# Softmax's tiles in PSUM, the bias one entry ahead, and the low parts of g on GpSimd

### Which function is being tuned?

```python
# x is (8, 512, 2048): eight entries, each with one of eight adapters
Bx = jnp.einsum('bni,bri->bnr', x, B[adapter_ids])
y = jnp.einsum('bnr,bor->bno', Bx, A[adapter_ids])
xf = y.reshape(-1, H)
routing = softmax(xf @ gate_w.T, axis=1)          # 8 experts
in_scale = routing @ in_channel_scale
out_scale = routing @ out_channel_scale
out = xf * in_scale @ sign(weight).T * out_scale + bias
return x + out
```

### What was edited?

The softmax's `ex` (exponentials) and `rd` (rest) move from SBUF to a free part of the PSUM bank of the logits, and the routing is computed a second time into PSUM (`rtp`), from which its bf16 parts are split. GpSimd adds the bias to the next entry's rows instead of the current one's, group by group as they have been transposed. GpSimd also subtracts the high part of g to make the low part in the loop; ahead of the loop VectorE still does.

```diff
--- before.py
+++ after.py
@@ -110,11 +110,9 @@
         adapter = sb("adapter", [1, NB], I32)
         isnew = sb("is_new", [1, NB], I32)
         mx = sb("logit_max", [P, T], F32)
-        ex = sb("exps", [P, T, E], F32)
         sm = sb("exp_sum", [P, T], F32)
         rs = sb("exp_sum_inv", [P, T], F32)
         rt = sb("routing", [P, T, E], F32)
-        rd = sb("routing_rest", [P, T, E], F32)
         rparts = sb("routing_parts", [P, T, PARTS, PARTS, E], BF16)
         pn = sb("p_rows", [P, T, R, E], F32)
 
@@ -135,6 +133,9 @@
         psM2 = [psM[:], psPre[:, NPRE - 1]]
         psB = [*psM2, psT[:, 0], psT[:, 1]]
         acc = psA[:, 0:T * BW].rearrange("p (t w) -> p t w", t=T)
+
+        spare = [psA[:, T * BW + i * T * E:T * BW + (i + 1) * T * E].rearrange("p (t e) -> p t e", t=T) for i in range(3)]
+        ex, rtp, rd = spare
         psR = psT[:, 0, 0:QW // 2].bitcast(BF16).rearrange("p (t n) -> p t n", t=T)
         psMax = psPre[:, 1, 0:P]
         psR0 = psOs[:, 0:QW // 2].bitcast(BF16).rearrange("p (t n) -> p t n", t=T)
@@ -422,28 +423,63 @@
                         pool.wait_ge(bc_ok, 2)
                         take_weights(a01[0], 0)
                         take_weights(a01[1], 1)
+            def add_bias(par, q):
+                for t in range(T):
+                    xs = xb[:, par, t, q * QW:(q + 1) * QW]
+                    nc.gpsimd.tensor_tensor(xs, xs, biasb[:, q * QW:(q + 1) * QW], ALU.add).then_inc(xbias_ok, 1)
+
             pool.wait_ge(bias_in, 16)
+            for q in range(Q):
+
+                pool.wait_ge(xtr_done, CQ * (q + 1))
+                add_bias(0, q)
 
             def body(k, ahead, ahead2):
                 if ahead2:
                     a = adapter_of(k.at(1, 2))
-                for s in range(UN):
-                    q, t = divmod(s, T)
-                    if s == 0:
-                        pool.wait_ge(xtr_done, k.at(UN, UN))
-                    xs = xb[:, k.par, t, q * QW:(q + 1) * QW]
-                    nc.gpsimd.tensor_tensor(xs, xs, biasb[:, q * QW:(q + 1) * QW], ALU.add).then_inc(xbias_ok, 1)
-                    if ahead2 and s == TAKE:
-
-
-                        pool.wait_ge(oscale_ok, k.at(UN, 2))
-                        take_weights(a, k.par)
-                    if ahead2 and s in GSLOT:
-                        grp = GSLOT[s]
-                        pool.wait_ge(glow_ok, k.at(Q, 2 * Q + grp - 1))
-                        if grp == 0:
-                            scale_for(a, k.at(1, 3), k.at(Q, 2 * Q))
-                        g_full(a, grp)
+
+                def next_g(grp):
+                    if not ahead2:
+                        return
+                    if grp == 0:
+
+                        pool.wait_ge(glow_ok, 2 * Q)
+                        scale_for(a, k.at(1, 3), k.at(Q, 2 * Q))
+                    g_full(a, grp)
+
+                def next_low(grp):
+                    if not ahead2:
+                        return
+                    sl = slice(grp * CQ, (grp + 1) * CQ)
+                    pool.wait_ge(ghigh_ok, k.at(Q, 2 * Q + grp + 1))
+                    nc.gpsimd.tensor_tensor(g[:, k.par, 1, sl, :], gtmp[:, grp % 2], g[:, k.par, 0, sl, :],
+                                            ALU.subtract).then_inc(glow_ok, 1)
+                    if grp + 2 < Q:
+
+                        pool.wait_ge(glow_ok, k.at(Q, 2 * Q + grp + 1))
+
+                def next_bias(q):
+                    if not ahead:
+                        return
+                    pool.wait_ge(xtr_done, k.at(C, C + CQ * (q + 1)))
+                    add_bias(1 - k.par, q)
+
+                next_g(0)
+                next_g(1)
+                next_bias(0)
+                next_low(0)
+                next_g(2)
+                next_low(1)
+                next_g(3)
+                next_bias(1)
+                next_low(2)
+                next_bias(2)
+                next_low(3)
+                if ahead2:
+
+                    pool.wait_ge(oscale_ok, k.at(UN, 2))
+                    take_weights(a, k.par)
+                next_bias(3)
                 if not ahead:
                     pool.wait_ge(xbias_ok, k.at(UN, UN))
                     for q in range(Q):
@@ -677,7 +713,7 @@
                 V.tensor_copy(bc[:, n * HALF:(n + 1) * HALF, :, R:BW],
                               psM2[n].rearrange("p (c a e) -> p c a e", c=HALF, a=NA)).then_inc(bc_ok, 1)
 
-            CH = 8
+            CH = 9
 
             def softmax(b, op):
 
@@ -705,25 +741,27 @@
                     V.reciprocal(rs[:], sm[:]).then_inc(chain, 1)
                 if op == "routing":
                     after(3)
-                    V.tensor_tensor(rt[:], ex[:], rs[:].unsqueeze(2).broadcast_to([P, T, E]),
-                                    ALU.mult).then_inc(chain, 1)
+
+                    V.tensor_tensor(rt[:], ex[:], rs[:].unsqueeze(2).broadcast_to([P, T, E]), ALU.mult).then_inc(chain, 1)
+                    V.tensor_tensor(rtp[:], ex[:], rs[:].unsqueeze(2).broadcast_to([P, T, E]), ALU.mult).then_inc(chain, 1)
                 if op == "rows":
                     after(4)
                     V.tensor_tensor(pn[:], bx.unsqueeze(3).broadcast_to([P, T, R, E]),
                                     rt[:].unsqueeze(2).broadcast_to([P, T, R, E]), ALU.mult).then_inc(rp_ok, 1)
                 if op == "part 0":
-                    parts(0, rt).then_inc(chain, 1)
+                    after(5)
+                    parts(0, rtp).then_inc(chain, 1)
                 if op == "rest 0":
-                    after(5)
-                    V.tensor_tensor(rd[:], rt[:], rparts[:, :, 0, 0, :], ALU.subtract).then_inc(chain, 1)
+                    after(6)
+                    V.tensor_tensor(rd[:], rtp[:], rparts[:, :, 0, 0, :], ALU.subtract).then_inc(chain, 1)
                 if op == "part 1":
-                    after(6)
+                    after(7)
                     parts(1, rd).then_inc(chain, 1)
                 if op == "rest 1":
-                    after(7)
+                    after(8)
                     V.tensor_tensor(rd[:], rd[:], rparts[:, :, 1, 0, :], ALU.subtract).then_inc(chain, 1)
                 if op == "part 2":
-                    after(8)
+                    after(9)
                     parts(2, rd).then_inc(rp_ok, 1)
 
             for w in range(3, WT):
@@ -761,9 +799,6 @@
                         softmax(nxt, op)
                     if s >= 1:
                         add_tile(s - 1)
-                    if ahead2 and s - 2 in GSLOT:
-                        grp = GSLOT[s - 2]
-                        g_low(k.par, grp, k.at(Q, 2 * Q + grp + 1))
                     for op in second:
                         softmax(nxt, op)
                 add_tile(UN - 1)
```

### What does the profiler show before the change?

The page is one execution under the profiler, slowest core; times in us unless marked ns, Lnnn a source line. Parts: engine busy times, 40 slices in busy tenths (PEclk is TensorE's granted clock), DMA queues, the critical chain, the costliest instruction groups (busy, mean ns, idle before and its releaser), DMA issues.

```text
span 449.6 us, 7080 instructions
## 1 busy us (share of the span) xinstructions
PE 393.4 (88%) x2134; PEld 208.3 (46%) x2135; DVE 263.6 (59%) x443; ACT 211.7 (47%) x355; POOL 221.9 (49%) x205
## 2 busy tenths in 40 slices
PE   0879999999599999898699999888699999897794
PEld 0766666544244445454344544454344454442331
DVE  5754533477944365378934473479834475459785
ACT  1567864566334333565333524565343433562342
POOL 3360205339903990049905980069706995029522
PEclk9999999999999999999999999999999999998698
DMA  7999976316464343445463254446473244622256
GB/s 262 411 412 412 412 287 232 145 68 213 173 206 155 125 186 108 175 186 190 183 223 151 93 187 168 150 158 228 154 262 100 89 185 158 217 95 93 109 208 244
DMA packets 40942, 87.79 MB, mean 195 GB/s; under 512 B 4698, under 2 KB 5850, under 8 KB 38618
## 3 DMA queue, kind: packets, MB, share of 16 engines
q1 hardware_dynamic: 40922, 87.53, 53.3%
HBM read 53.67 MB, written 33.55 MB: 194 GB/s over the span
## 4 chain that ended last, share of the span: by engine, by line
PE 64%; issue 9%; DVE 9%; ACT 6%; DMA 5%; POOL 4%; SPq 1%; ACTq 1%; DVEq 0%
PE ps_m L810 21%; PE ps_pre L962 16%; PE ps_x_T L787 9%; PE ps_p_T L796 7%; DMA x_rows<-in_L_ffn_weight_dram 5%; PE ps_oscale L960 4%; POOL x_rows L435 4%; ACT scaled L544 3%; DVE x_rows L750 3%; DVE ps_pre L759 2%; PE ps_pre L810 2%; ACT x_T L466 1%; PE ps_pre L830 1%; PE ps_p_T L804 1%; PE ps_oscale L830 1%
## 5 line engine op out<-in xcount | busy, mean ns | idle before, releaser
L435 POOL TENSOR_TENSOR x_rows<-x_rows,bias_rows 128x512 f32<-128x512 f32 x128 | 162.5, 1301 | 42.8 <-PE ps_x_T L787 42.8
L759 DVE TENSOR_TENSOR ps_pre<-ps_pre,scaled 128x512 f32<-128x512 f32 x124 | 86.4, 697 | 142.0 <-ACT scaled L544 99.4
L962 PE MATMUL ps_pre<-m_rows,p_T 128*128 128x512 f32 x256 | 135.9, 612 | 22.5 <-DVE x_rows L750 22.2
L466 ACT ACTIVATE x_T<-ps_x_T 128x512 f32<-128x512 f32 x128 | 74.8, 596 | 130.5 <-PE ps_x_T L787 111.5
L402 POOL TENSOR_TENSOR g_full<-a_cols,in_scale_entry 128x512 f32<-128x512 f32 x32 | 42.5, 1331 | 149.4 <-DVE g_parts L621 147.9
L810 PE MATMUL ps_m<-sign_w_T,g_parts 128*128 128x512 f16 x448 | 103.7, 379 | 3.3 <-ACT scaled L544 3.3
L544 ACT ACTIVATE scaled<-ps_oscale 128x512 f32<-128x512 f32 x128 | 76.2, 596 | 31.3 <-PE ps_oscale L960 30.4
L787 PEld LDWEIGHTS ps_x_T<-ident,x_rows 128*128 128x128 f32 x512 | 60.5, 140 | 57.0 <-issue 49.9
L750 DVE TENSOR_TENSOR x_rows<-ps_pre,x_rows 128x512 f32<-128x512 f32 x124 | 83.7, 680 | 0.0
L787 PE MATMUL ps_x_T<-ident,x_rows 128*128 128x128 f32 x512 | 76.0, 275 | 0.5 <-issue 0.2
L810 PEld LDWEIGHTS ps_m<-sign_w_T,g_parts 128*128 128x128 f16 x448 | 42.4, 98 | 60.5 <-issue 17.4
(11 more groups left out here) (110 smaller groups left out, 208.7 us busy)
## 6 DMA issues: line engine op xcount, KB each, us to landing
x_rows<-in_x_dram SPq DMA_DIRECT2D x32, 1024.0 KB, 5.1
out_dram<-x_rows SPq DMA_DIRECT2D x31, 1024.0 KB, 4.2
x_rows<-in_L_ffn_weight_dram SPq DMA_DIRECT2D x16, 1024.0 KB, 11.3
a_cols<-in_L_cond_A_dram SPq DMA_DIRECT2D x1, 1024.0 KB, 6.0
m_rows<-in_L_cond_B_dram SPq DMA_DIRECT2D x1, 1024.0 KB, 8.3
bias_rows<-in_L_ffn_bias_dram SPq DMA_DIRECT2D x1, 1024.0 KB, 10.4
out_dram<-x_rows SPq DMA_DIRECT2D x4, 256.0 KB, 3.7
out_scale_stack<-p_T SPq DMA_DIRECT2D x9, 32.0 KB
```

What stands on the lines that cost most here:

```text
L435: nc.gpsimd.tensor_tensor(xs, xs, biasb[:, q * QW:(q + 1) * QW], ALU.add).then_inc(xbias_ok, 1)
L466: nc.scalar.activation(xT[:, u % XTB], psT[:, u % 2, :].rearrange("p (t n) -> p t n", t=T), ACT.Copy).then_inc(xT_ok, 1)
L759: V.tensor_tensor(to, pre, by, ALU.mult).then_inc(mul_done, 1)
L962: mm(psPre[:, bank(k, s)], pT[:, k.par, t, :], m[:, sl], start=True, stop=True).then_inc(pre_done, 1)
```

### What were the times without the change?

| what | us |
|---|---|
| time, median of 3 | 453.09 |
| time of the profiled execution | 451.34 |
| its span | 449.6 |
| TensorE busy in 100 to 120 us | 14.97 of 20 |
| TensorE busy in 200 to 220 us | 14.59 of 20 |
| TensorE busy in 300 to 320 us | 14.59 of 20 |
| TensorE busy in 400 to 410, and in 410 to 420 us | 8.92 and 5.01, of 10 each |
| one bias addition on GpSimd (L435), least and median | 1.254 and 1.269 |
| one group of `g_full` on GpSimd (L402), mean | 1.331 |

### What happened to the run time?

Faster: a run takes 4.6% less time than it did.

The kernel after takes 432.84 us (median of four runs, 431.85 to 433.54) beside 453.66 us for the kernel before; the ratio is 0.9535, with a 95% interval of 0.9491 to 0.9579. The profiled execution took 433.40 us, and its span is 431.6 us, 18.0 less than before.

The account below looks back on a forecast made before the run. TensorE was taken to bound nearly everything, except in holes where it waits for VectorE's addition. The loop's holes were to give 12 us and the last 6 us, sum 18 us, for a forecast of 435 us, 428 to 443.

Parts of the forecast that it names:

- The main cause: Softmax without covering matmuls: VectorE's operations on SBUF alone stretch while GpSimd works, a cast from 0.21 to 1.20 us.
- The holes in the loop: Near 100, 200 and 300 us: of 5.4 us idle in each, about 4 should come back, 12 us in all.
- Tiles in PSUM: Softmax in the holes: routing, two rests and three parts fall to about 0.2 us each, some 3 us per hole.
- The low part of g on VectorE: In the middle of VectorE's softmax chain in the loop's holes: moving it takes away 1.75 us more.
- The last hole: At 400 to 420 us: no low part but longer stretches; should give 6 us with the clock held.
- with the clock held: Condition on the last hole's 6 us: its idle drops the clock to 0.64, a matmul pair taking 2.08 instead of 1.13 us.
- The bias ahead: GpSimd's bias for the next entry: mainly clears GpSimd from the last entry; no VectorE wait named it, counted as nothing.
- The danger that did not come: GpSimd delivers g or bias late, ScalarE stalls, six loop entries lose 4 us each, ending at 459 us; slower given 0.03.

### Why was the prediction right, and where its terms were off?

The forecast was 435 us from 453, and 432.84 was measured.

**The main cause.** VectorE's small softmax operations, which had all their operands in SBUF, waited for GpSimd's bias additions; where the next entry keeps its adapter, no matmuls of m cover this, and TensorE waited for VectorE's next tile. That wait was 22.2 us of the profiled execution before and 6.8 after, 15.4 of the 18.0 us by which the span fell. In PSUM the same operations take 0.19 to 0.26 us, with GpSimd as busy beside them as before. Two runs show it from both sides: with only these tiles moved to PSUM the kernel took 437.87 us, some 17 of the 21 us gained, and with the tiles left in SBUF and GpSimd's bias additions thinned to one column it took 431.96. With the other two parts of the change and no PSUM tiles it took 457.99 (452.29 to 460.49), no faster than the kernel before in the same set of runs (451.76 to 456.87).

This is the rule of the Trainium skill, SBUF — State Buffer, section "Who interferes with whom": a VectorE instruction with two inputs in SBUF contends with a GpSimd instruction that reads SBUF, and one with at most one such input, outside the modes that use two ports, does not. The traces agree: a subtraction with both inputs in SBUF had a median of 0.684 us before and 0.181 with GpSimd's additions thinned, while the tiles' multiplications, with one input in PSUM, kept a mean of 0.697 and 0.698 us in both. The casts, with one input in SBUF, stretched as well, from a least of 0.209 us to 1.216; by that rule they would have run in one of the modes that use two ports, which no run here shows.

**The holes in the loop**, the three stretches near 100, 200 and 300 us in which TensorE idles while the next entry keeps its adapter, were to give 4 us each, 12 in all. They gave 12.6, measured between the starts of the matmuls that complete the logits, in the two traces. The split was off, however. Tiles in PSUM were put at some 3 us a hole, and gave 3.3 alone. The low part of g on VectorE was put at 1.75 us more, the whole of one stretched operation, and gave 0.9 in the mean: the three stretches sum to 144.90 us with PSUM tiles alone, and to 142.09 with the low part moved to GpSimd too. Where it still stretched with PSUM tiles alone, to 1.77 and 1.75 us, moving it gave 1.3 us; in the third hole it took 0.68 there, and moving it gave 0.2. So the price of the stretched operation was too high, and the sum did not show it, as it had been cut to 4 us.

**The last hole**, at 400 to 420 us before, was to give 6 us "with the clock held". In the profiled execution the clock was not held: the granted clock was 0.83 in 400 to 410 us, TensorE having waited 1.02 and 0.65 us for VectorE just ahead, and a pair of matmuls again took 2.07 us instead of 1.12. The end gave 4.6 us. With PSUM tiles alone, and with the whole change but for the bias ahead, the clock was 1.00 in that stretch after the same waits of 1.02 and 0.65 us, and the end gave 5.9 and 6.1; so the term was right but for the clock, whose fall cost 1.3 to 1.6 us (40.4 from the last landmark to the end, less 39.1 and 38.9). By the Trainium skill, TensorE: Matmul & The Clock Gate, Part 1, a gate set by how busy the array has been halves its clock; the 2.07 against 1.12 us agrees with a half-speed clock, and no run here tells why it fell in this trace, and with the thinned bias additions (0.83 too), and not in the other two.

**Not counted:** the stretch before the first hole gained 0.8 us; the softmax at the prologue's end had a cast of 1.21 us at 81.20 before, and 0.8 us came with PSUM tiles alone as with thinned bias additions. The median fell by 20.8 us and the spans of the profiled executions by 18.0: the profiled execution of the kernel before, 451.34 us, was quicker than each of its four timed runs (452.38 to 455.74), and that of the kernel after, 433.40, was 0.6 above its median.

**The bias ahead** of its entry was counted as nothing, because no wait of VectorE named GpSimd. With the bias back in its own entry the kernel took 433.44 us, so on top of the other two parts it was worth nothing that these runs can show. The reason given does not carry that, though: a stretched operation shows in no wait. With the tiles in SBUF and the bias ahead, the stretch from the last landmark to the end took 38.7 us instead of 45.0, so for the last hole the bias ahead does by itself what the PSUM tiles do.

**The danger that did not come** was that GpSimd, with more to do, would deliver g late and hold ScalarE. Its low part takes 1.164 us in the mean, and it is GpSimd that waits, by the view of waits of the kernel after, for 120 us on:

```profile
POOL g_parts L455 <- ACT g_parts L496: 64.4, 16, 11.1
...
POOL x_rows L429 <- PE ps_x_T L822: 37.4, 6, 10.5
```

Among the waits of ScalarE none names GpSimd. With 65 us spent waiting for the high parts, it had room for the 24 subtractions, 27.9 us in all.

### What carries over to other kernels?

When one operation of a fixed size shows a least duration and a median several times apart, look at what another engine does at that time before changing the operation: here the least of 0.209 us and the median of 0.772 gave the cost of contention away. In this kernel a small tile that VectorE reads again and again in a serial chain was better in spare PSUM than in SBUF while GpSimd streamed through SBUF. A wait of this kind has no line among VectorE's waits in these profiles, since it counts as busy time; it shows one engine further on, as TensorE's wait for VectorE. Taking a stretched operation out of the chain gave less than its stretched length here: 1.3 us for one of 1.75, and 0.2 for one of 0.68.

### What was not expected of the hardware?

A VectorE operation can wait for more than one GpSimd instruction: with the tiles in SBUF and the bias in runs of four, a multiplication of 32 elements a row took 5.41 us, from 114.89 to 120.30, while GpSimd ran four additions and a multiplication without a gap from 114.98 to 120.26. It did not get in between two of them. With more work moved to GpSimd, its bias additions in runs of four and the tiles still in SBUF, the kernel was no faster than before (its runs took 452.29 to 460.49 us, those before 451.76 to 456.87), although VectorE had less to do.
